# Splitting the second attention's keys on GpSimd, and a power on GpSimd in place of ScalarE's reciprocal

### Which function is being tuned?

```python
Qn = Q / (norm(Q) + 1e-08)
Kn = K / (norm(K) + 1e-08)
dot = einsum('bhqd,bhkd->bhqk', Qn, Kn)
scores = (1.0 + dot) ** 2 / (0.1 + (1.0 - dot))
attn = scores / (sum(scores, axis=-1, keepdims=True) + 1e-06)
out = einsum('bhqk,bhkd->bhqd', attn, V)
x = x + out @ Wo + bo
```

### What was edited?

For a tile of keys VectorE now only copies the bank out. GpSimd then makes the high part and subtracts it in place. The copies have four buffers instead of two (the two new ones are those of `later_rest`, used by the earlier side tasks), the high parts keep two, and each has semaphores of its own. SyncE issues the stores of a unit's tasks one unit later than before. GpSimd's program follows the order of the units: group steps and key tasks alternate. The first value of a group's reciprocal is now the power -1 of the sums on GpSimd (`rec` from `den`), and ScalarE's logarithm and exponential for it are gone in this attention. The other attentions keep theirs.

```diff
+        nc.gpsimd.memset(R.yat_minus[:, :], -1.0).then_inc(made, 1)
...
-            later, later_high = s.sb("later", [P, 2, 512]), s.sb("later_high", [P, 2, 512], FP32R)
-            later_k, later_rest = s.sb("later_k", [P, 2, PARTS, 512], BF16), s.sb("later_rest", [P, 2, 512])
+            later, later_high = s.sb("later", [P, 4, 512]), s.sb("later_high", [P, 2, 512], FP32R)
+            later_k, later_rest = s.sb("later_k", [P, 2, PARTS, 512], BF16), later[:, 2:4, :]
...
                     if kind in ("keys", "values"):
                         n = later_tasks.index((kind, b, i)) - n_parts
+                        g, c = divmod(i, CHUNKS)
+                        if kind == "keys":
+                            sp.wait_ge(keys_low, n + 1)
+                            sp.dma_start(R.c_k[b, g, 0][:, c * 512:(c + 1) * 512], later_high[:, n % 2, :].bitcast(FP32))\
+                                .then_inc(high_out[n % 2], 16)
                         sp.wait_ge(side_done, number[kind, b, i] + 1)
...
-                        for task in side_tasks(u):
+                        for task in side_tasks(u - 1):
                             put_away(sp, *task)
...
+                def key_parts(b, i):
+                    n = later_tasks.index(("keys", b, i)) - n_parts
+                    raw, high = later[:, n % 4, :], later_high[:, n % 2, :]
+                    pool.wait_ge(side_done, number["keys", b, i] + 1)
+                    if n >= 2:
+                        pool.wait_ge(high_out[n % 2], 16 * (n // 2))
+                    nc.gpsimd.tensor_copy(high, raw).then_inc(keys_high, 1)
+                    pool.wait_ge(keys_high, n + 1)
+                    nc.gpsimd.tensor_tensor(raw, raw, high.bitcast(FP32), ALU.subtract).then_inc(keys_low, 1)
+
+                def group(gr):
                     a, d, r = accs[:, gr % 2, :], den[:, gr % 2, :], rec[:, gr % 2, :]
-                    pool.wait_ge(den_rec, gr + 1)
+                    if yat:
+                        pool.wait_ge(den_ready, gr + 1)
+                        link(nc.gpsimd.tensor_tensor(r, d, R.yat_minus[:, 0:1].broadcast_to([P, 512]), ALU.pow))
+                    else:
+                        pool.wait_ge(den_rec, gr + 1)
...
+                for u in range(units if yat else 0):
+                    if u and after(u - 1) is not None:
+                        group(after(u - 1))
+                    for kind, b, i in side_tasks(u):
+                        if kind == "keys":
+                            key_parts(b, i)
+                for gr in range(GR - 1 if yat else 0, GR):
+                    group(gr)
...
-                    if yat and u and after(u - 1) is not None:
-                        sums(after(u - 1))
-                sums(GR - 1)
+                if not yat:
+                    sums(GR - 1)
...
-                        nc.vector.tensor_copy(later_high[:, at % 2, :], ps[:, :]).then_inc(keys_high, 1)
-                        dve.wait_ge(keys_high, at + 1)
-                        nc.vector.tensor_tensor(later[:, at % 2, :], ps[:, :], later_high[:, at % 2, :].bitcast(FP32),
-                                                ALU.subtract).then_inc(side_done, 1)
+                        nc.vector.tensor_copy(later[:, at % 4, :], ps[:, :]).then_inc(side_done, 1)
```

More of the change, by code:

```diff
@@ L585, in stage_attend @@
         if yat:
-            later, later_high = s.sb("later", [P, 2, 512]), s.sb("later_high", [P, 2, 512], FP32R)
-            keys_high = s.sem("keys_high")
-            later_k, later_rest = s.sb("later_k", [P, 2, PARTS, 512], BF16), s.sb("later_rest", [P, 2, 512])
+            later, later_high = s.sb("later", [P, 4, 512]), s.sb("later_high", [P, 2, 512], FP32R)
+            later_k, later_rest = s.sb("later_k", [P, 2, PARTS, 512], BF16), later[:, 2:4, :]
+            keys_high, keys_low = s.sem("keys_high"), s.sem("keys_low")
+            high_out = [s.sem(f"high_out{i}") for i in range(2)]
             later_step, later_mid, later_parts = s.sem("later_step"), s.sem("later_mid"), s.sem("later_parts")
-            later_out, parts_out = ([s.sem(f"{n}{i}") for i in range(k)] for n, k in (("later_out", 2), ("parts_out", 2)))
+            later_out, parts_out = ([s.sem(f"{n}{i}") for i in range(k)] for n, k in (("later_out", 4), ("parts_out", 2)))
         else:
@@ L634, in stage_attend @@
         n_parts, n_keys = B * KE * CHUNKS, B * G * CHUNKS
-        def stores(m):
-            return m + min(m, n_keys // 2)
         before = [] if yat else [("max", g, k) for g in range(AHEAD) for k in range(MU)] + [
@@ L661, in put_away @@
                         n = later_tasks.index((kind, b, i)) - n_parts
+                        g, c = divmod(i, CHUNKS)
[3 more added lines that the diff above has]
+                                .then_inc(high_out[n % 2], 16)
                         sp.wait_ge(side_done, number[kind, b, i] + 1)
-                        g, c = divmod(i, CHUNKS)
                         out = R.c_k[b, g, 1][:, c * 512:(c + 1) * 512] if kind == "keys" else R.c_v[b, i]
[L665 to L668, removed]
+                        sp.dma_start(out, later[:, n % 4, :]).then_inc(later_out[n % 4], 16)
                 def place(gr):
@@ L686, in _ @@
                             load(u // UPG - 1 + G)
-                        for task in side_tasks(u):
+                        for task in side_tasks(u - 1):
                             put_away(sp, *task)
+                    for n in range(4):
+                        sp.wait_ge(later_out[n], 16 * ((len(later_tasks) - n_parts + 3 - n) // 4))
                     for n in range(2):
-                        sp.wait_ge(later_out[n], 16 * stores((len(later_tasks) - n_parts + 1 - n) // 2))
-                    for n in range(2):
+                        sp.wait_ge(high_out[n], 16 * (n_keys // 2))
                         sp.wait_ge(parts_out[n], 16 * (n_parts // 2))
@@ L720, in parts @@
                     nc.gpsimd.tensor_tensor(out[:, 0, :], rest, out[:, 1, :], ALU.subtract).then_inc(later_parts, 1)
-                for n in range(n_parts if yat else 0):
-                    parts(n)
-                for gr in range(GR):
-                    a, d, r = accs[:, gr % 2, :], den[:, gr % 2, :], rec[:, gr % 2, :]
-                    pool.wait_ge(den_rec, gr + 1)
+                def key_parts(b, i):
[8 more added lines that the diff above has]
+                def group(gr):
+                    a, d, r = accs[:, gr % 2, :], den[:, gr % 2, :], rec[:, gr % 2, :]
+                    if yat:
[3 more added lines that the diff above has]
+                        pool.wait_ge(den_rec, gr + 1)
                     link(nc.gpsimd.tensor_tensor(d, d, r, ALU.mult))
@@ L734, in _ @@
                     pool.wait_ge(divided, gr + 1)
+                for n in range(n_parts if yat else 0):
+                    parts(n)
+                for u in range(units if yat else 0):
[6 more added lines that the diff above has]
+                    group(gr)
             @block.tensor
@@ L917, in side @@
                         at = later_tasks.index((kind, gr, i)) - n_parts
[L918 to L922, removed]
-                        nc.vector.tensor_copy(later_high[:, at % 2, :], ps[:, :]).then_inc(keys_high, 1)
-                        dve.wait_ge(keys_high, at + 1)
-                        nc.vector.tensor_tensor(later[:, at % 2, :], ps[:, :], later_high[:, at % 2, :].bitcast(FP32),
-                                                ALU.subtract).then_inc(side_done, 1)
+                        if at >= 4:
+                            dve.wait_ge(later_out[at % 4], 16 * (at // 4))
+                        elif at >= 2:
+                            dve.wait_ge(later_parts, n_parts)
+                        nc.vector.tensor_copy(later[:, at % 4, :], ps[:, :]).then_inc(side_done, 1)
                         return
@@ L2530, in build @@
         R.ones_row = sb("ones_row", [1, P])
-        R.yat_one, R.yat_peak = sb("yat_one", [P, 1]), sb("yat_peak", [P, 1])
+        R.yat_one, R.yat_peak, R.yat_minus = (sb(n, [P, 1]) for n in ("yat_one", "yat_peak", "yat_minus"))
         R.rope = sb("rope_t", [P, 2, ST, D])
```

### What does the profiler show before the change?

How to read it: one execution, slowest core, us unless ns; L and a number is a source line. 1 busy time by engine, 2 the same in 40 slices (tenths; PEclk the granted TensorE clock), 3 DMA queues, 4 the chain that set the end, 5 groups by cost and what they waited for, 6 DMA issues and landing times. The chain is left out here.

```text
span 1438.9 us, 21444 instructions
## 1 busy us (share of the span) xinstructions
PE 1143.9 (79%) x7132; PEld 769.5 (53%) x7132; DVE 913.9 (64%) x1724; ACT 698.0 (49%) x957; POOL 500.5 (35%) x436
## 2 busy tenths in 40 slices
PE   5467788489999986978883849947999994299995
PEld 4323344252223315978882727734555642299995
DVE  7858777459998823556665757535677644365554
ACT  3368898223675672334431224535666442255441
POOL 2542221243121123422244342423777592610014
PEclk9779999676999995999997869976999996599998
DMA  5164521170313502243324063034132001452324
GB/s 170 61 183 151 161 88 59 29 176 1 67 34 88 114 1 74 86 134 107 89 82 140 8 176 80 12 87 118 30 89 59 1 0 46 155 162 77 111 87 146
DMA packets 110024, 127.37 MB, mean 89 GB/s; under 512 B 17505, under 2 KB 93170, under 8 KB 109154
## 3 DMA queue, kind: packets, MB, share of 16 engines
q1 hardware_dynamic: 101138, 107.89, 26.7%
q0 software_dynamic: 4752, 13.09, 2.6%
q10 hardware_dynamic: 4032, 5.03, 1.2%
HBM read 85.05 MB, written 40.79 MB: 87 GB/s over the span
## 5 line engine op out<-in xcount | busy, mean ns | idle before, releaser
L954 DVE TENSOR_REDUCE xaa_mx<-xaa_side 128x1 f32<-128x512 f32 x256 | 158.4, 681 | 16.8 <-PE xaa_side L790 16.5
L869 ACT ACTIVATE xaa_probs<-xaa_sc 128x1024 f32<-128x1024 f32 x128 | 125.8, 1021 | 87.3 <-PE xaa_sc L812 87.1
L1193 POOL TENSOR_TENSOR c_total<-c_total,c_probs 128x1024 f32<-128x1024 f32 x48 | 114.1, 2377 | 39.9 <-ACT c_probs L1337 35.6
L790 PE MATMUL xaa_side<-xa_kst,xa_qst 96*128 96x512 bf16 x256 | 108.1, 427 | 9.8 <-DMA xa_qst<-xa_q_parts 5.7
L1337 ACT ACTIVATE c_probs<-c_sc 128x1024 f32<-128x1024 f32 x64 | 65.6, 1024 | 83.5 <-issue 46.9
L812 PE MATMUL xaa_sc<-xa_qst,xa_kst 98*128 98x512 bf16 x256 | 95.1, 389 | 1.6 <-ACT xaa_probs L869 1.3
L1365 DVE TENSOR_REDUCE c_mx<-c_side 128x1 f32<-128x512 f32 x128 | 82.5, 682 | 13.6 <-PE c_side L1215 13.1
L969 DVE SCALAR_TENSOR_TENSOR yaa_probs<-yaa_sc,yaa_lnb 128x1024 f32<-128x1024 f32 x64 | 76.5, 1216 | 15.5 <-ACT yaa_lnb L879 13.2
L876 ACT ACTIVATE yaa_lnb<-yaa_sc,yat_one 128x1024 f32<-128x1024 f32 x64 | 70.7, 1104 | 19.6 <-PE yaa_sc L812 19.1
L879 ACT ACTIVATE yaa_lnb<-yaa_lnb,yat_peak 128x1024 f32<-128x1024 f32 x64 | 73.6, 1150 | 2.1
L2103 POOL TENSOR_TENSOR f_cell_l<-f_raw,f_cell_h 128x768 fp32r<-128x768 f32 x18 | 33.3, 1849 | 114.5 <-ACT f_cell_h L2282 114.5
(11 more groups left out here) (567 smaller groups left out, 3624.3 us busy)
## 6 DMA issues: line engine op xcount, KB each, us to landing
g_raw<-in_L_ffn_W SPq DMA_DIRECT2D x64, 256.0 KB, 3.2
c_kraw<-c_keys SPq DMA_DIRECT2D x32, 256.0 KB, 5.3
c_keys<-yaa_later SPq DMA_DIRECT2D x16, 256.0 KB, 2.0
c_keys<-yaa_later_high SPq DMA_DIRECT2D x16, 256.0 KB, 2.4
c_values<-yaa_later SPq DMA_DIRECT2D x16, 256.0 KB, 2.0
f_raw<-in_L_ffn_w_gate SPq DMA_DIRECT2D x32, 128.0 KB, 2.3
f_raw<-in_L_ffn_w_up SPq DMA_DIRECT2D x32, 128.0 KB, 2.4
f_raw<-in_L_ffn_w_down SPq DMA_DIRECT2D x32, 128.0 KB, 2.5
```

Of the source, the lines that this page charges most:

```text
L790: last = nc.tensor.matmul(ps[:, :], qst[0:ROWS, h, qt * P:(qt + 1) * P], kst[0:ROWS, h, half * 512:(half + 1) * 512], start=True, stop=True)
L869: nc.scalar.activation(probs[:, u % PR, 0:cols], sc[u % NS][:, 0:cols], ACT.Exp, scale=float(D) ** -0.5).then_inc(probs_ready, 1)
L954: ins = nc.vector.tensor_reduce(out=out[:, i // 2 % 4, i // 8, i % 2:i % 2 + 1], in_=ps[:, :], op=ALU.max, axis=AX.X)
L1193: nc.gpsimd.tensor_tensor(out, probs[:, (u - 1) % PR, :] if kt == 1 else out, probs[:, u % PR, :], ALU.add).then_inc(summed, 1)
```

### How long did it take before?

| | |
|---|---|
| median of 3 runs | 1441.14 us (1436.9 to 1445.63) |
| the profiled execution's own time | 1441.81 us |
| its span | 1438.9 us |
| busy: TensorE, VectorE, ScalarE, GpSimd | 1143.9, 913.9, 698.0, 500.5 us |
| mean granted TensorE clock | 0.881 |

### What did the forecast say?

GpSimd was to become the bound: two powers in the tail end at 279.5 us, less 10 us won in the loop, 4 us late, plus 4 us queueing: +8 us, 1449 us, between 1428 and 1490 us.

### Did it help?

The edit cost 40.9% of the run time.

The kernel went from 1440.68 us (median of 6 runs) to 2028.13 us (median of 6, 2026.79 to 2034.79): 1.4093 times as long, 95% interval 1.4067 to 1.4118, or 587 us more. The prediction was 1449 us and its range ended at 1490.

The account below looks back on a forecast made before the run.

Parts of the forecast that it names:

- the price of the power: First attention's reciprocals on GpSimd: a power per group estimated at eight products of 1.27 us, 10 us.
- a power of 15 us: Slower case for GpSimd's power per group: 15 us instead of 10 us gives about 1485 us.
- GpSimd would become the bound: First attention: GpSimd has 149 us of work from about 119 us on and ends near 268 us at the earliest.
- the queue would form only in the tail: After the seventh group's sums at 249.89 us, two powers stand one behind the other, 2 x 14.8 us, to 279.5 us.
- the prediction's own sum: GpSimd's work from the first group's sums at about 119 us: 8 x 14.8 + 31 = 149 us, ending near 268 us.
- a loop 10 us shorter: First attention's score loop: work taken off ScalarE and VectorE shortens it by 10 us, as not all of it shows.
- 4 us of queueing: GpSimd's group steps queueing behind the key tasks add perhaps 4 us more.
- ScalarE sets the pace: First attention's score loop: ScalarE is busy 55.11 of 65.30 us (keys) and 54.98 of 62.00 us (values).
- ScalarE's lost instructions: Score loop: a logarithm and an exponential less per group, about 1.26 us with gaps, seven inside the loop: 8.8 us.
- VectorE's shorter key task: Keys' stretch: one 0.69 us subtraction less per task frees the side bank earlier; may give back 3 us of ScalarE's idle time.

### Why was the prediction wrong?

**The cause.** A power of 128 x 512 values on GpSimd takes 81.92 us. Eight of them, each followed by 4.8 us of the old steps, make GpSimd the bound of the stage: the last quotient ended at 852.7 us instead of 265.7, 587.0 us later, and the kernel's median is 587 us higher. The kernel before with nothing but the power took 1992.91 us, 551 us of the 587; the whole change without the power took 1436.78 us against 1441.53. The other 36 us are the key tasks, which cost that much only as they stand in one queue with the powers.

**The step that failed: the price of the power.** I estimated 10 us as eight products of 1.27 us, because no row priced a power on this engine. It was 81.92 us, eight times as much. The range, up to 1490 us, had no room for what I did not know: its upper end stood on a power of 15 us, one and a half times the guess. The Trainium skill's GPSIMD Engine Reference, in "Elementwise — side-by-side cycle accounting", counts about 2.6 cycles per element for a two-input sum, with a clock of 1.2 GHz in "Specifications"; this case's product of 512 columns took 1.26 us, 2.95 of those cycles per column, near it. By that clock the power's 0.159 us per column is about 191 cycles, an estimate: a count for sums and products does not carry over to a power.

**What held.** That GpSimd would become the bound and that its groups would queue one behind the other came about. That the queue would form only in the tail, behind the seventh group, did not: at 86.73 us per group it formed from the first group on. With 86.73 us in place of 14.8 us per group, the prediction's own sum gives 119 + 8 x 86.73 + 31 = 844 us for the last quotient; 852.7 was measured, and 8.4 us of the rest are GpSimd's waits for stores of the high parts.

**A second step that failed: a loop 10 us shorter, and 4 us of queueing.** With the power cut to 64 of the 512 columns a power took 10.53 us, the price assumed, and the kernel took 1479.63 us, not 1449. From the first group's first step on GpSimd to the fifth group's it took 105.2 us there, against 86.8 in the kernel before. GpSimd ran key tasks and groups in one fixed order, and this stretch held all 16 key tasks of 1.9 us and four groups of 16 us; VectorE's copies of the key tiles waited 30.7 us in all for buffers. With the key tasks back on VectorE and the same power it took 86.8 us again, and the kernel 1459.89 us. I had counted GpSimd's total work over the stage and found that it just fitted; but the key tasks all fall into the stage's first half, where it did not fit, while before the fifth to seventh groups GpSimd waited 13.3 us for sums. The Trainium skill's Perfetto Trace Analysis, in "Tensor Engine Instruction (MATMUL, LD_WEIGHTS)", says that GpSimd's execution queue is strictly first in, first out; the timeline of the whole change agrees, with the first key task starting at 206.22 us, behind the group that began at 119.44, though VectorE had copied its tile out by 119.96.

**A third step: that ScalarE sets the pace.** Of the loop's gain I gave 8.8 us to ScalarE's lost instructions and 3 us to VectorE's shorter key task. With the keys' parts moved to GpSimd and the reciprocals on ScalarE the score loop was 7.8 us shorter in the profiled executions (162.9 us against 170.7); taking the reciprocals off ScalarE as well, with a 1.04 us product in the power's place, shortened it by 2.4 us more. In the run with the power on 64 columns and the keys on VectorE, ScalarE had lost the same instructions, no engine of the loop waited for GpSimd, and the loop was 1.0 us shorter than before (169.7 us). ScalarE's wait for TensorE's scores grew instead: from 19.1 to 29.0 us in that last run, and from 11.8 to 20.7 us between the other two. So a freer ScalarE mostly waits in the ring of three score banks that TensorE, ScalarE and VectorE pass round. TensorE's score matmuls waited in turn for VectorE's weights (15.5 us in the run with the product), which points to VectorE; whether its lost subtraction or the side bank that comes free earlier gave the 7.8 us was not told apart. The 10 us that I expected of the loop came about with the product, but by luck, mostly from the other half.

Of these gains of the loop the median times show only 3 to 4 us (by their ratios to the kernel before, 0.9971 and 0.9979). In the profiled executions the last quotient ended at 259.5 us with the reciprocals on ScalarE and at 257.4 us with the product, against 265.7, and the rest of the kernel took 1179.7 and 1173.0 us against 1173.2. One profile of each cannot tell whether the rest takes part of the gain back or merely differs from one execution to the next; this stays open.

### What carries over to other kernels?

An operation that no trace has priced on an engine is not a multiple of one that has been: time one small piece of it alone before it is put into a loop, and until then let the range include a factor of ten or more. Before work moves to an engine with time to spare, look at the stretch in which the work will fall and at what stands there already in that engine's program, not at its busy share over the whole stage. And a busy share of 84 to 89% does not make an engine the bound: what its idle time ends on says whether taking work off it can pay.

### What did the runs show of the hardware?

- A `pow` on GpSimd costs 0.159 us per column of 128 rows plus 0.3 us, by its two sizes (81.92 us for 512 columns, 10.53 us for 64); at 512 columns that is 79 times a product with the same operands (1.04 us). The eight, on the sums of eight different groups, ran within 0.06% of each other (81917 to 81969 ns). From 679.34 us to the next instruction's start at 761.33 are 81.99 us, so the duration is real; the Trainium skill's Perfetto Trace Analysis, in "GPSIMD Engine Instruction", says to time this engine by such spacing. Why it is so slow, and whether another exponent would be faster, was not tried.
- A product with one operand read from a single column took 1.04 us, one with two full tiles 1.26 us.
- While the loop mostly stood still (260 to 860 us after the change, TensorE busy 91.62 of 600.00 us) the granted TensorE clock was 0.57 of full speed, a mean near the lower of its two levels, 1.2 GHz. While the keys were made in the kernel before, with TensorE busy 50.24 of 65.30 us, it was 0.95, near the upper level of 2.4 GHz.
